# A layer's last turn inside the product ahead of it, with a buffer of its own for the turned sums

**Profiler page.** One profiled execution on the slowest core, in us unless ns is written; L12 is line 12 of the kernel. 1 busy time (PEld: TensorE's weight loads), 2 busy tenths in 40 slices (PEclk: granted clock), 3 DMA queues, 4 the chain that ended last, 5 costly groups with the idle time before them and its releaser, 6 DMA issues.

```text
span 3351.6 us, 83518 instructions
## 1 busy us (share of the span) xinstructions
PE 3102.3 (93%) x9628; PEld 1668.6 (50%) x9629; DVE 1782.1 (53%) x5065; ACT 1634.0 (49%) x2464; POOL 2341.8 (70%) x2469
## 2 busy tenths in 40 slices
PE   8399999999999969999999999978999999999999
PEld 7244444454444434454455445534555555555554
DVE  8644444444444435555555555544555555555554
ACT  0055454455555534555555555544555555555554
POOL 0277777777777757777777777747777777777772
PEclk9999999999999989999999999999999999999999
DMA  4777777777777767888888888857777777777773
GB/s 164 273 233 238 239 240 240 238 240 240 240 235 242 233 186 236 252 261 252 251 251 251 254 253 252 254 189 221 232 240 239 235 239 238 234 232 233 234 227 114
DMA packets 284596, 783.90 MB, mean 234 GB/s; under 512 B 62378, under 2 KB 62547, under 8 KB 283753
## 3 DMA queue, kind: packets, MB, share of 16 engines
q0 software_dynamic: 196560, 644.25, 64.0%
q10 hardware_dynamic: 55824, 102.78, 8.9%
q1 hardware_dynamic: 31368, 29.86, 2.9%
HBM read 725.30 MB, written 51.38 MB: 232 GB/s over the span
## 4 chain that ended last, share of the span: by engine, by line
PE 43%; POOL 30%; issue 15%; DMA 4%; ACTq 2%; ACT 2%; DVE 2%; SPq 1%; DVEq 1%; POOLq 1%; PEldq 0%
POOL rows L390 29%; PE agg_ps L959 18%; PE prod_ps L902 7%; PE agg_ps L955 5%; PE agg_ps L956 5%; PE prod_ps L906 5%; DMA rows<-table,src_body 3%; PE turn_ps L871 2%; ACT part_hi L544 1%; PE turn_ps L914 1%; PE agg_ps L926 1%; SPq L337 1%; ACTq L237 1%; PE turn_ps L918 1%; DMA table<-rows 1%
## 5 line engine op out<-in xcount | busy, mean ns | idle before, releaser
L390 POOL DMA_INDIRECT rows<-table,src_body x2418 | 2297.6, 950 | 940.3 <-issue 905.3
L541 ACT ACTIVATE hi_ps<-rows 128x512 fp32r<-128x512 f32 x1248 | 707.8, 593 | 1234.9 <-DMA rows<-table,src_body 850.4
L959 PE MATMUL agg_ps<-rows,whole_hot 128*128 128x512 f32 x2340 | 1130.7, 603 | 0.0
L804 DVE TENSOR_TENSOR part_lo<-rows,hi_ps 128x512 fp32r<-128x512 f32 x1248 | 799.7, 680 | 584.6 <-ACT hi_ps L541 583.0
L955 PE MATMUL agg_ps<-part_hi,onehot 128*128 128x512 f32 x1248 | 653.8, 524 | 171.2 <-ACT part_hi L544 147.6
L544 ACT ACTIVATE part_hi<-rows 128x1024 fp32r<-128x1024 f32 x624 | 649.6, 1041 | 0.0
L798 DVE TENSOR_SCALAR onehot<-window,dst_rel 128x128 fp32r<-128x128 bf16 x1248 | 322.4, 312 | 590.3 <-issue 485.9
L959 PEld LDWEIGHTS agg_ps<-rows,whole_hot 128*128 128x128 f32 x2340 | 450.0, 192 | 327.0 <-issue 271.6
L956 PE MATMUL agg_ps<-part_lo,onehot 128*128 128x512 f32 x1248 | 496.2, 398 | 0.0
L955 PEld LDWEIGHTS agg_ps<-part_hi,onehot 128*128 128x128 f32 x1248 | 238.3, 191 | 414.6 <-issue 386.2
L798 DVE TENSOR_SCALAR whole_hot<-window,dst_rel 128x128 f32<-128x128 bf16 x1248 | 315.1, 303 | 0.0
(11 more groups left out here) (116 smaller groups left out, 1882.3 us busy)
## 6 DMA issues: line engine op xcount, KB each, us to landing
tail<-table SPq DMA_DIRECT2D x4992, 2.0 KB
rows<-table,src_body POOLq DMA_INDIRECT x2418
mine<-table ACTq DMA_DIRECT2D x98, 256.0 KB
table<-z ACTq DMA_DIRECT2D x98, 256.0 KB
pair<-x_rows ACTq DMA_DIRECT2D x49, 256.0 KB
pair<-table ACTq DMA_DIRECT2D x49, 256.0 KB
y_rows<-z ACTq DMA_DIRECT2D x49, 256.0 KB
rows<-x_rows SPq DMA_DIRECT2D x3, 2048.0 KB, 19.5
```

The source lines that it names most:

```text
L390: pool.indirect_dma_start(place, None, table[layer], bass.IndirectOffsetOnAxis(ap=src_body[:, b, s, c:c + 1], axis=0))\
L541: act.activation(hi_ps[:, (s * PAIRED + c) % HI_BANKS, :], rows[:, s, c * D:(c + 1) * D], ACT.Copy).then_inc(hi_ps_made, 1)
L804: dve.tensor_tensor(part_lo[:, s % SPLIT, c * D:(c + 1) * D], rows[:, s, c * D:(c + 1) * D], hi_ps[:, (s * PAIRED + c) % HI_BANKS, :], ALU ...
L959: last = pe.matmul(to, hot, from_rows, start=False, stop=closes and c == CHUNKS - 1)
```

**Old kernel.**

- median of 3 runs: 3351.13 us (3350.97 to 3353.11)
- profiled execution: 3353.36 us, span 3351.6 us
- busy shares of the span: TensorE (PE) 93%, GpSimd (POOL) 70%, VectorE (DVE) 53%, ScalarE (ACT) 49%
- chain that ended last: PE 43%, POOL 30%, issue 15%, DMA 4%, ACT 2%, DVE 2%
- mean granted TensorE clock: 0.984

**Task.**

```python
def gcn(x, W, b):                     # layers 0 and 1
    h = x @ W
    deg = segment_sum(ones, dst) + 2.0
    dinv = rsqrt(deg)
    agg = segment_sum(h[src] * (dinv[src] * dinv[dst])[:, None], dst)
    return agg + h * (2.0 * dinv * dinv)[:, None] + b

h = relu(gcn(relu(gcn(x, W1, b1)), W2, b2))
x = layernorm(x + h)
out_l = segment_sum((x @ W_l.T + b_l)[src], dst) / maximum(deg_without_the_2, 1.0)[:, None]   # layer 2
out = layernorm(x + out_l + x @ W_r.T)
```

**Change tried.** At a layer's end the turn of the last tile is issued in the midst of the product of the tile ahead: in layers 0 and 1 after half of its matmuls, in layer 2 between the product of the sums and that of the own rows. The turned sums (and in layer 2 the turned own rows) of the last tile go to two pieces of `rows`, the gather buffer, instead of `aggT` and `pair`. In layers 1 and 2 ScalarE's copy of the turned sums stands in front of the store of tile 44 instead of behind it.

```diff
--- before.py
+++ after.py
@@ -212,6 +212,7 @@
         own_made = [sem(f"own_made{n}") for n in range(3)]
 
         tiles = []
+        last_sums, last_own = rows[:, 0, 0:D], rows[:, 0, D:2 * D]
         scale_of = [dinv, dinv, rmean]
         stored_to = [table[1], table[2], out]
 
@@ -417,12 +418,12 @@
                     act.activation(agg_sb[:, :], agg_ps[:, bass.ds(t % SUMS, 1), :], ACT.Identity,
                                    scale=scale_of[layer][:, bass.ds(t, 1)]).then_inc(agg_taken[layer], 1)
 
-                def take_turned(k):
+                def take_turned(k, sums_to=aggT[:, :], own_to=pair[:, 1, :]):
 
                     act.wait_ge(turned[layer], k + 2)
                     if layer == 2:
-                        act.activation(pair[:, 1, :], turn2_ps[:, :], ACT.Copy)
-                    act.activation(aggT[:, :], turn_ps[:, :], ACT.Copy).then_inc(aggT_made[layer], 1)
+                        act.activation(own_to, turn2_ps[:, :], ACT.Copy)
+                    act.activation(sums_to, turn_ps[:, :], ACT.Copy).then_inc(aggT_made[layer], 1)
 
                 def relu_first(k):
 
@@ -571,8 +572,8 @@
                 if normed:
                     store(back(act, t, 5))
                     normalise(back(act, t, 4))
+                    take_turned(t, last_sums, last_own)
                     store(back(act, t, 4))
-                    take_turned(t)
                     for k in range(t - 2, t + 1):
                         normalise(k - 1)
                         take_root(k)
@@ -890,22 +891,31 @@
             for layer in range(3):
                 weight = [weight_a, weight_b, weight_l][layer]
 
-                def multiply(k):
-
-                    pe.wait_ge(aggT_made[layer], k + 1)
-                    pe.wait_ge(prod_free[layer], k + 1)
+                def multiply_sums(k, sums=aggT[:, :], steps=range(KD)):
+
+                    if 0 in steps:
+                        pe.wait_ge(aggT_made[layer], k + 1)
+                        pe.wait_ge(prod_free[layer], k + 1)
                     to = prod_ps[:, bass.ds(k % 2, 1), :]
-                    if layer < 2:
+                    if layer < 2 and 0 in steps:
 
                         pe.matmul(to, ones[:, :], bias_pair[:, layer, :], start=True, stop=False)
+                    for j in steps:
+                        last = pe.matmul(to, sums[:, j * P:(j + 1) * P], weight[:, j, :], start=(layer == 2 and j == 0),
+                                         stop=(layer < 2 and j == KD - 1))
+                    if layer < 2 and KD - 1 in steps:
+                        last.then_inc(prod_done[layer], 1)
+
+                def multiply_own(k, own=pair[:, 1, :]):
+                    to = prod_ps[:, bass.ds(k % 2, 1), :]
                     for j in range(KD):
-                        last = pe.matmul(to, aggT[:, j * P:(j + 1) * P], weight[:, j, :], start=(layer == 2 and j == 0),
-                                         stop=(layer < 2 and j == KD - 1))
+                        last = pe.matmul(to, own[:, j * P:(j + 1) * P], weight_r[:, j, :], start=False, stop=(j == KD - 1))
+                    last.then_inc(prod_done[layer], 1)
+
+                def multiply(k, sums=aggT[:, :], own=pair[:, 1, :]):
+                    multiply_sums(k, sums)
                     if layer == 2:
-                        for j in range(KD):
-                            last = pe.matmul(to, pair[:, 1, j * P:(j + 1) * P], weight_r[:, j, :], start=False,
-                                             stop=(j == KD - 1))
-                    last.then_inc(prod_done[layer], 1)
+                        multiply_own(k, own)
 
                 def turn(k):
 
@@ -1032,9 +1042,15 @@
                     with pe.Fori(first, LAST) as t:
                         step(as_tile(pe, t))
                 pe.nop()
-                multiply(LAST - 1)
-                turn(LAST)
-                multiply(LAST)
+                if layer == 2:
+                    multiply_sums(LAST - 1)
+                    turn(LAST)
+                    multiply_own(LAST - 1)
+                else:
+                    multiply_sums(LAST - 1, steps=range(KD // 2))
+                    turn(LAST)
+                    multiply_sums(LAST - 1, steps=range(KD // 2, KD))
+                multiply(LAST, last_sums, last_own)
 
 
 def kernel(x, src, dst, L0_gnn_W1, L0_gnn_b1, L0_gnn_W2, L0_gnn_b2, L1_gnn_W_l, L1_gnn_b_l, L1_gnn_W_r):
```

**Forecast.** The prediction took the three layer ends as serial, so savings there count in full: 0.7 + 4.0 + 1.2 = 5.9 us (0.18%) off, giving 3345.2 us, range 3342.8 to 3348.2, with the main loops unchanged.

**After the run.** Change in run time: -0.17%.

The changed kernel takes 3345.97 us (median of 22 runs, 3344.42 to 3348.71), the kernel before in the same comparison 3351.56 us (22 runs, 3348.54 to 3355.04). The ratio is 0.9983 with a 95% interval of 0.9977 to 0.9989: 5.6 us faster.

A forecast was written before the change was run, and what follows sets the result against it.

The forecast's parts named there:

- Savings at a layer's end count in full, three times only: At the three layer ends nothing overlaps any more, so what is saved counts in full but is paid three times only.
- Layer 0, 0.7 us: Layer 0's end: the rest of the product covers the copy of the turned sums, removing TensorE's 0.69 us idle; 0.7 us.
- Layer 2, 1.2 us: Layer 2's end: the rest of the product covers the copy of the turned sums, removing TensorE's 1.18 us idle; 1.2 us.
- Layer 1, 2.4 us of waiting and 1.7 us of clock, of which 4.0 should be left: Layer 1's end: last product starts about 2.4 us earlier and takes 3.70 instead of 5.40 us; taken at 4.0 us.
- The stores and square roots that wait for the store before them end about when the product does, which costs 0.1 us: Layer 1's end: stores and square roots still waiting for the old store end about with the product; 4.0 instead of 4.1 us.
- The way it could have come out slower, the clock falling at the ends of layers 0 and 2 as the products are split: Every end: turns inside products lower the clock, layer 0's products 1.7 us slower each; 3357 us, chance of over 0.2% slower 0.05.

**Why the prediction was right.**

The main cause of the measured gain is one moved instruction on ScalarE at the end of layer 1. There the copy of the last tile's turned sums stood behind a store that had to wait for the store before it to land, and waited 2.43 us for that. Moving this copy ahead of the store, and nothing else, cut the layer's end from 22.01 to 17.83 us, 4.2 of the 6.2 us by which the three ends became shorter; the whole kernel then took 3348.86 us beside 3351.88. Of the 4.2 us, 2.5 are waiting of TensorE that went, and 1.7 are its last product, which took 3.70 instead of 5.40 us because the clock no longer fell. The other 2.1 us come from the turn inside the product: with that part alone, the ends of layers 0 and 2 were 0.73 and 1.44 us shorter and layer 1's as long as before (22.12 us).

- *Savings at a layer's end count in full, three times only.* The ends saved 6.24 us by the traces, the medians differ by 5.6. The forecast sum was 5.9, the forecast time 3345.2 us, measured 3345.97.
- *Layer 0, 0.7 us.* Measured 0.75. TensorE went from the product of tile 47 to that of tile 48 without idling.
- *Layer 2, 1.2 us.* Measured 1.44, a little more than the idle time of 1.18. After idling, the first matmuls took 3.70 us and began at a standstill; without it they take 3.60 us and begin 0.17 us before the ones ahead have ended (3330.39 against 3326.96 + 3.60). 1.18 + 0.10 + 0.17 = 1.45.
- *Layer 1, 2.4 us of waiting and 1.7 us of clock, of which 4.0 should be left.* Measured 4.05, by sizes that differ in part. From the start of the stretch to the last product it took 8.68 us before (2230.89 to 2239.57) and 6.11 after (2228.31 to 2234.42), 2.57 less; the product took 3.70 instead of 5.40 us. That these are two separate gains was shown by filling TensorE's idle time with three matmuls while the copy stayed behind the store: the product took 3.70 us at a granted clock of 1.00 and the end was 2.01 us shorter, 1.70 by the product and 0.3 by a copy that came that much earlier.
- *The stores and square roots that wait for the store before them end about when the product does, which costs 0.1 us.* They end a little later, and they now decide. In the changed kernel the product ends at 2234.86 + 3.70 = 2238.56 us, but VectorE is busy with the tile ahead until after 2238.7 and takes the product at 2238.81, 0.25 us after its end; before the change it was 0.03 us (2245.39, 2245.42). So 0.22 of 2.57 + 1.70 = 4.27 us were lost again. That 0.17 us more waiting went than forecast and 0.12 us more was lost nearly cancel, and that 4.05 meets 4.0 so closely is partly luck. The chain that ended last goes back from VectorE through a store and a load, not through TensorE's products (start, length, what):

```profile
2229.54 2.63 DMA pair<-x_rows
...
2232.64 3.09 DMA table<-z
...
2235.80 0.35 ACTq L475
...
2236.20 0.81 ACT z L446
...
2238.67 0.09 DVE moments L752
...
2238.81 0.65 DVE z L734
```

  With the copy moved alone, the product ended 10.32 us into its stretch, with the turn inside as well 10.25: in both the copy starts only when ScalarE has normalised. VectorE took the product 0.05 us after its end with the copy moved alone (2240.28, 2240.33), and the 0.07 us that the turn adds were lost in the stores. So the turn inside the product brings nothing in layer 1: 17.96 us with it, 17.83 without.
- *The way it could have come out slower, the clock falling at the ends of layers 0 and 2 as the products are split.* It did not: with the turn inside, layer 0's half product took 1.88 us and the whole one after it 3.70, and layer 2's halves 3.60 us each.

Two rules of the Trainium skill bear on this. Its page "PSUM — Partial Sum Buffer", section "Engine vs sequencer instructions", says: "ScalarE/VectorE/GpSimdE queues are strict FIFO." The trace agrees: before the change the turned sums were ready at 2236.40 us and ScalarE was free from 2236.49, and the copy still started at 2238.92, once the store ahead of it in the list had been issued. Its page "TensorE: Matmul & The Clock Gate", section "Part 1: The HAM clock gate", says that the array runs at 1.2 GHz when it has been idle and at 2.4 GHz when busy. The trace agrees: the granted clock was 0.53 over 2240.10 to 2243.30 us after the idle time, close to the lower of the two, and 1.00 for the product when that time was filled.

**What to carry to other kernels.**

At a serial end, look at the list of the engine that hands work on, here ScalarE: an instruction that is ready may stand behind a wait that has nothing to do with it, and moving it can be worth more than an overlap, here 4.2 us against 2.1. Where TensorE idles ahead of its last product, price the product at both clocks, as the idle time may be paid for twice. Then ask which chain runs beside the shortened one: here VectorE, held by the chain of stores, took the product 0.25 us after its end, so that a still earlier product alone would have brought nothing.

**What the runs showed that was not expected.**

The clock did not fall while TensorE idled: over the 3.17 us of idle time the granted clock was still 1.00, and the low clock (0.53 over 2240.10 to 2243.30) fell upon work that had begun again at 2239.57. An idle time of 3.28 us, with the turn inside the product and the copy behind the store, had the same effect (the product took 5.40 us again); 1.18 us at the end of layer 2 had none (granted clock 1.00 over the two products behind it). And a 128x512 f32 matmul with a 128x128 f32 operand stands in the trace as two passes of about 0.43 us each (six gave twelve passes and 5.32 us), so that a filling meant for an idle time of 3.17 us held TensorE for 5.32.
